# Scores ahead of P times V from the third key tile of each head on, in a differential attention kernel

### What is the reference?

```python
B, N, H, HD = 4, 1024, 16, 8             # 64 heads (b, h), two softmaxes each
def sdpa(qi, ki):
    s = jnp.einsum('bnhd,bmhd->bhnm', qi, ki) * scale
    p = jax.nn.softmax(s, axis=-1)
    return jnp.einsum('bhnm,bmhe->bhne', p, v)      # v is 16 wide
a1 = sdpa(q[:, :, :, 0], k[:, :, :, 0])
a2 = sdpa(q[:, :, :, 1], k[:, :, :, 1])
o = a1 - lam * a2
o = _rms_norm(o, sub_norm_w, EPS) * (1.0 - LAMBDA_INIT)
```

### Which lines change?

From the third key tile on (`kt >= LAG`, where P times V belongs to the same head as the scores) the two scores of each half stand ahead of the half of P times V. At the first two key tiles of a head the order stays: P times V first. The turn of the previous head's O (`turn_entry`) at key tile 4 now comes right behind the second half of P times V of the tile before.

```diff
                 for kt in range(TB):
                     first, second = pair_at(g, 2 * kt), pair_at(g, 2 * kt + 1)
-                    pv_before(g, kt, 0)
+                    own = kt >= LAG
+                    if not own:
+                        pv_before(g, kt, 0)
                     if 4 * kt == TURN_AT and g > 0:
                         turn_entry(g)
                     scores_t(g, kt, 0)
                     if first is not None:
                         smax(first, (1, 0))
                     scores_t(g, kt, 1)
-                    pv_before(g, kt, 1)
+                    pv_before(g, kt, 0 if own else 1)
                     scores_t(g, kt, 2)
                     if second is not None:
                         smax(second, (1, 0))
                     scores_t(g, kt, 3)
+                    if own:
+                        pv_before(g, kt, 1)
```

### Where does the old version spend its time?

The page is one execution under the profiler, slowest core; times in us unless marked ns, Lnnn a source line. Parts: engine busy times, 40 slices in busy tenths (PEclk is TensorE's granted clock), DMA queues, the critical chain, the costliest instruction groups (busy, mean ns, idle before and its releaser), DMA issues.

```text
span 1838.4 us, 39515 instructions
## 1 busy us (share of the span) xinstructions
PE 1713.9 (93%) x15489; PEld 742.3 (40%) x15490; DVE 1477.7 (80%) x1674; ACT 1386.0 (75%) x2624; POOL 507.9 (28%) x1018
## 2 busy tenths in 40 slices
PE   6670999999999999999999999999999999999998
PEld 5330788888888322222222222222222222222226
DVE  5663677777776799999999999999999999999813
ACT  4221544554454699999999999999999999999993
POOL 1375000000000044545454545451212121212230
PEclk9895999999999999999999999999999999999999
DMA  8686323321120311111111111111111111100002
GB/s 296 222 255 191 97 90 98 101 92 60 57 92 24 114 37 47 37 45 38 44 40 45 42 41 42 42 38 28 26 28 26 29 26 28 27 10 5 5 1 92
DMA packets 105657, 122.28 MB, mean 67 GB/s; under 512 B 25728, under 2 KB 79616, under 8 KB 104448
## 3 DMA queue, kind: packets, MB, share of 16 engines
q1 hardware_dynamic: 99328, 102.98, 19.0%
q0 software_dynamic: 6144, 16.79, 2.8%
HBM read 72.77 MB, written 46.40 MB: 65 GB/s over the span
## 4 chain that ended last, share of the span: by engine, by line
PE 64%; ACT 27%; DVE 3%; DMA 3%; SPq 2%; issue 2%; ACTq 0%; DVEq 0%
ACT arena_t L720 24%; PE banks L1090 18%; PE banks L1078 11%; PE banks L1145 10%; PE banks L1125 10%; PE banks L1060 8%; PE banks L1165 2%; ACT o_raw L699 2%; PE banks L1011 2%; PE banks L1227 2%; SPq L381 1%; DMA q_stack<-arena_q 1%; DMA k_stack<-arena_q 1%; PE banks L1108 1%; DVE arena_q L816 1%
## 5 line engine op out<-in xcount | busy, mean ns | idle before, releaser
L881 DVE TENSOR_REDUCE row_half<-banks 128x2 f32<-128x1024 f32 x1024 | 1187.1, 1216 | 137.2 <-PE banks L1060 135.3
L720 ACT ACTIVATE arena_t<-banks 128x512 f32<-128x512 f32 x2048 | 1082.7, 599 | 46.5 <-PE banks L1078 21.0
L1090 PE MATMUL banks<-arena_t,v_ring 128*17 128x256 f32 x8192 | 643.4, 386 | 25.2 <-ACT o_raw L699 25.1
L1090 PEld LDWEIGHTS banks<-arena_t,v_ring 128*17 128x17 f32 x8192 | 136.2, 95 | 409.3 <-issue 242.5
L1078 PE MATMUL banks<-arena_q 50*128 50x512 bf16 x960 | 284.1, 383 | 0.0
L1078 PE MATMUL banks<-qk_ring 50*128 50x512 bf16 x896 | 266.1, 387 | 5.2 <-DVE arena_r L938 2.5
L1060 PE MATMUL banks<-arena_q 48*128 48x512 bf16 x960 | 269.7, 384 | 0.0
L1060 PE MATMUL banks<-qk_ring 48*128 48x512 bf16 x896 | 251.3, 384 | 1.6 <-DVE row_half L881 1.6
L684 ACT ACTIVATE arena_t<-banks 128x512 f32<-128x512 f32 x128 | 76.5, 598 | 209.6 <-PE banks L1125 200.9
L586 POOL TENSOR_TENSOR neg_parts<-row_neg,ones_bf 128x16 bf16<-128x16 f32 x64 | 16.6, 259 | 729.2 <-DVE row_neg L888 729.0
L1145 PE MATMUL banks<-w_parts,hidden_parts 128*128 128x256 f32 x1536 | 196.3, 286 | 0.0
(11 more groups left out here) (135 smaller groups left out, 1316.3 us busy)
## 6 DMA issues: line engine op xcount, KB each, us to landing
slot_rows<-arena_r SPq DMA_DIRECT2D x8, 1024.0 KB, 8.8
arena_r<-slot_rows SPq DMA_DIRECT2D x16, 512.0 KB, 5.0
expert_rows<-arena_r SPq DMA_DIRECT2D x16, 512.0 KB, 3.3
q_stack<-arena_q SPq DMA_DIRECT2D x24, 256.0 KB, 3.5
k_stack<-arena_q SPq DMA_DIRECT2D x24, 256.0 KB, 3.6
arena_q<-q_stack SPq DMA_DIRECT2D x360, 16.0 KB
qk_ring<-q_stack SPq DMA_DIRECT2D x336, 16.0 KB
v_heads<-arena_v SPq DMA_DIRECT2D x4, 1088.0 KB, 6.8
```

The source lines that it names most:

```text
L720: nc.scalar.activation(probs[:, kt % PSLOTS, q, :], banks[:, ST_BANKS[ring_place(i) % 3], :], ACT.Exp).then_inc(exp_done, 1)
L881: nc.vector.tensor_reduce(halves[:, :, j // 2], banks[:, SMAX_PAIRS[m % 2]:SMAX_PAIRS[m % 2] + 2, :], AX.X, ALU.max, negate=True).then_inc ...
L1090: mm = pe.matmul(banks[QUAD * q:QUAD * q + VP, OT_BANK, columns], v_ring[:, g % SLOTS, kt, :], probs[:, kt % PSLOTS, q, columns], start=(k ...
```

### How fast was the old version?

| | before |
|---|---|
| time, median of 3 runs | 1841.15 us (1839.63 to 1841.46) |
| the profiled execution: time, span | 1840.35 us, 1838.4 us |
| granted clock, 1200 to 1400 us | 1.00 |
| PE busy | 1713.9 us (93%) |
| DVE busy | 1477.7 us (80%) |
| ACT busy | 1386.0 us (75%) |
| P times V matmuls (L1090) | x8192, 643.4 us busy |
| scores (L1078) | x1856, 284.1 + 266.1 us busy |
| exps (L720) | x2048, 1082.7 us busy, 599 ns of one |
| row maxima (L881) | x1024, 1187.1 us busy, 1216 ns of one |
| copy of O (L699), 1000 to 1400 us | x22, 593 ns of one |

### What was expected?

TensorE and ScalarE alternate in setting the pace, through a loop over each head. Its terms gave 18.65 us, a mean loss of 0.34 us, times 62 heads 21 us; a little less was taken: 1860 us, range 1849 to 1868 us.

### Did it help?

The edit cost 0.9% of the run time.

The changed kernel takes 1857.86 us (1854.39 to 1859.46 in 7 runs), against 1841.15 us (1839.63 to 1842.34 in 8 runs). The ratio is 1.009, with a 95% interval from 1.0078 to 1.0101: slower by 0.9%. The profiled execution took 1857.64 us, its span is 1855.7 us, 17.3 us more than before.

The account below looks back on a forecast made before the run.

Parts of the forecast that it names:

- The old wait: First half of P times V of a new head waits for ScalarE's copy of O: 0.40 us each, 24.1 us in 60.
- The place of the two new neighbours: Two places per head where order swaps: scores 8 and 9 at the third key tile, two P-times-V halves at the boundary.
- the doubled scores at the third key tile: Scores 8 and 9 could fill the 0.40 us wait, but score 9 needs the bank exp 6 reads, after the copy.
- the doubled halves at the head boundary: Two halves of P times V stand back to back ahead of score 0, which ScalarE needs next; 0.56 us added.
- The sum: Loop closing over a head: 18.65 us against 18.42 even and 18.19 odd; mean loss 0.34 us, times 62 heads 21 us.
- score 0 to copy: Loop term from score 0 to the start of ScalarE's copy of O, in an even head: 3.64 us.
- copy to exp 6: Loop term on ScalarE, from the start of the copy of O to exp 6: 0.47 us.
- exp 6 to score 9: Loop term where exp 6 frees score 9's bank: exp 6 0.60 us, then 0.04 us to score 9.
- score 9 to score 0: Loop term on TensorE to the next head's score 0: 13.34 us, plus the new half's 0.56 us.
- the extra half of P times V: Half of P times V that is new ahead of score 0 at the head boundary, priced at 0.56 us.
- the present mean: Head length in the kernel before, from 18.42 us for an even head and 18.19 us for an odd one.
- the last eight heads: Heads at the kernel's end, said to have no row maxima and more slack, so a little less loss was taken.

### Why was the prediction right?

A head has the scores 0 to 31, four to a key tile, and ScalarE takes exp i of score i; the scores share three banks, so that as a rule a score must wait for the exp of the score three before it. The main cause of the outcome: from the third key tile on the scores stand ahead of P times V, so score 9 of each head has no P times V before it to pass the time, and must wait for exp 6, which ScalarE runs only behind its copy of the last head's O; and the half of P times V that was put behind now lies between score 9 and the next score 0, for which ScalarE waits in turn. A head grew from 18.339 to 18.584 us. Shown by: with the exps, the copy and the row maxima all made short, the new order was 4.0 us faster than the old one (1790.31 and 1794.27 us) in place of 16.7 us slower; and with the row maxima alone short, the head in the new order stayed at 18.579 us, so ScalarE by itself is enough to make it. The last two heads, which have no row maxima, agree: from copy to copy 17.27 us before and 17.49 us after. (With the row maxima short the time was 1852.21 us, 5.65 us less; 3.1 us of the 3.5 us between the two profiled spans come from behind the sixtieth head, where TensorE waits once for VectorE, 1.84 us in the changed kernel and 1.59 us in the kernel before.)

**The old wait is not a gain to be had.** The prediction said that the 0.40 us that TensorE waited for the copy, 24 us in all, would not come back, since score 9 is bound to exp 6 behind the same copy. Right: that wait is gone, and TensorE waits 24.7 us before scores, in 53 waits.

**The place of the two new neighbours.** It named the doubled scores at the third key tile and the doubled halves at the head boundary. Right, and the loss is more general than it was put: with the new order at the third key tile alone, the doubled halves in the middle of the head, the time was 1857.15 us; with the new order from the fourth key tile on, away from the copy, 1857.86 us. In that last kernel the doubled scores waited for an exp that had itself waited for its score.

**The sum.** It set 18.65 us a head; 18.57 were measured, term by term: score 0 to copy 3.64 us (1226.55 to 1230.19; set 3.64), copy to exp 6 0.47 us (set 0.47), exp 6 to score 9 0.68 us (1230.66 to 1231.34; set 0.64, of which 0.04 for the step from the exp to the score stands in none of the prediction's rows), score 9 to score 0 13.78 us (1212.77 to 1226.55; set 13.90). The term that was mis-sized is the extra half of P times V. It was priced at 0.56 us, the distance from a half to the score behind it, but two halves in a row take 0.99 us from start to score, so the second adds 0.43. The Trainium skill, "TensorEngine Tiling (Array Packing)", section Key Properties, says that a change of tiling mode drains TensorE, and the new order has one change fewer there and back; the saving of 0.13 us agrees with that, but no run here sets the drain apart. Also the present mean was taken a little low: an odd head takes 18.23 us (copies at 1221.62 and 1239.85) where 18.19 were set, and the mean over the heads is 18.339 where 18.305 followed. Both misses make the loss too large: it is 0.245 us a head in place of 0.34. Times 59 heads that is 14.5 us of the 17.3 us of span; the other 2.8 us lie outside them, 0.7 us ahead of the first copy and 2.1 us behind the sixtieth, and no term of the sum had them. The prediction also took a little off because the last eight heads have no row maxima and more slack. That reason was wrong: only the last two have none, and there a head still grew by 0.22 us. That 1860 us came so close to 1857.86 us is partly luck: 0.10 us too much a head, 6 us in all, stands against these 2.8 us and the 2 us or so that were taken off.

**What the prediction left out.** VectorE. It looked at ScalarE's three score banks and not at the two pairs of row-maximum banks, which the same double step asks to be freed early. In the changed kernel this wait shows (10.8 us in 29 waits of TensorE's loads), but in nearly every head VectorE lets go before exp 6 does: the row-maximum matmuls of an even head started at 1212.25, a score follows such a start by 0.23 us elsewhere, so VectorE would have let score 9 go at about 1212.48, and exp 6 let it go at 1212.77. It is a second gate, 0.3 us away, and cost next to nothing yet: with the row maxima short the 59 heads took 0.3 us less in all. With exps of half the columns and a short copy, and the row maxima whole, 15.75 us of loss remained (1804.17 and 1819.92 us). In the even heads VectorE's gate had taken over (18.01 us before, mostly 18.24 to 18.34 in the new order). The odd heads, which have no second row-maximum pair at that place, lost 0.20 us (17.69 and 17.89), and there score 9 still followed exp 6. So the loss needed neither the copy nor a busy ScalarE; it went only with exps of 64 columns and short row maxima together.

**The expectation that failed later.** Moving the copy behind exp 6 in the changed kernel should have given 18 us and gave 6 (1851.98 us). The step that failed is that score 9 was followed as the only gate, but score 11 needs exp 8, and exp 8 has all of ScalarE's work before it wherever the copy stands. With the old order the same move cost 30.9 us (1871.79 against 1840.93), one exp a head, since there P times V waits for the copy directly.

The Trainium skill, "Perfetto Trace Analysis", section Optimization Strategy, reads a gap that repeats for a stretch as a possible sign that there isn't enough SBUF or PSUM for the next tile. The trace agrees in that the gap of 0.59 us before score 9, in every odd head, ends when exp 6 has read the bank that this score needs. A fourth score bank was not tried, since the eight are taken, so that it would close the gap is not shown.

### What carries over to other kernels?

A reordering that only turns a steady alternation by half a step leaves TensorE's work as it is and still makes two seams: a place where two producers' steps meet, which asks the consumers to free banks sooner than they can, and a place where none stands, at which they run dry. Price both by following the loop through the consumer and back, not by adding up the waits of the busiest engine. A consumer with time to spare is no way out by itself: with exps of 0.38 us in place of 0.60 the odd heads still lost 0.20 us, since a bank has to go from score to exp and back. And follow every consumer of what the doubled step writes, since the next one may stand a few tenths of a microsecond behind the first.

### What did the runs show of the hardware?

Two halves of P times V in a row take TensorE 0.99 us from start to the next score, one half 0.56 us. From start to end an exp of 512 columns takes 0.60 us, of 256 columns 0.38 us, of 64 columns 0.22 us: an eighth of the columns leaves over a third of the time. A row maximum of 1024 columns takes 1.22 us, of 256 columns 0.43 us.
